# Message stage of a graph network kernel: joined reduces, narrow gathered rows and dense copies

### Which function is being tuned?

```python
W00, W110, W01, W10 = (tpw[:, i * P:(i + 1) * P].reshape(-1, MUL, MUL) for i in range(4))
m0 = ALPHA * (einsum('eu,euw->ew', hs_e * sh0[:, None], W00)
              + INV_SQRT3 * einsum('eui,ei,euw->ew', hv_e, sh1, W110))
m1 = ALPHA * (einsum('eu,ei,euw->ewi', hs_e, sh1, W01)
              + einsum('eui,euw->ewi', hv_e * sh0[:, None, None], W10))
agg = segment_sum(concatenate([m0, m1.reshape(-1, 3 * MUL)], -1), dst, n_atoms) / sqrt(AVG_NEI)
```

### Which lines change?

Each row is gathered 32 wide from `x`, not 48 wide from a padded copy. ScalarE copies its first 8 columns twice into a new buffer `bss`, beside the copy to `hv`; `bsum_end` writes the third part of `bss`, and `product_a` reads `bss` in place of the rows. The columns of the weights are reordered, so that both products of a group lie alike and one reduce of 2304 elements sums them. `row_x` is one reduce and stands ahead of `bsum_end`. The gathers of a half wait for ScalarE's copies of that half in the iteration before, not for products.

```diff
--- before.py
+++ after.py
@@ -29,7 +29,7 @@
 HALFWAY = ITERS // 4
 LAST_T = ITERS * CT
 REST = T - LAST_T
-XW = 3 * MUL + 3 * MUL
+XW = D
 NC = 6
 assert 0 < REST <= GT and ITERS % 2 == 0 and SLOTS % 2 == 0 and D // PIECE == SLOTS
 NJ = 98
@@ -76,7 +76,7 @@
 EPS = 1e-5
 
 
-def build(nc, x, x_wide, x_t, src, src_pe, src_rows, src_pex, src_rowsx, dst, dst_firsts, dst_edges, sh, radial_t, w1, b1, w2, b2, w3, b3, w_self,
+def build(nc, x, x_t, src, src_pe, src_rows, src_pex, src_rowsx, dst, dst_firsts, dst_edges, sh, radial_t, w1, b1, w2, b2, w3, b3, w_self,
           attn, base, nodes, out):
     dst_v = dst.rearrange("(p t) -> p t", p=P)
     dst_rows = dst.rearrange("(r c) -> r c", c=ROW)
@@ -152,6 +152,7 @@
         msgs_f = sb("msgs", [P, 120 * D])
         sums_f = sb("sums", [P, 120 * D])
         prod_f = sb("prod", [P, 2 * 2 * PA])
+        prod = [prod_f[:, 2 * i * PA:(2 * i + 2) * PA] for i in range(2)]
         prod_a = [prod_f[:, 2 * i * PA:(2 * i + 1) * PA] for i in range(2)]
         prod_b = [prod_f[:, (2 * i + 1) * PA:(2 * i + 2) * PA] for i in range(2)]
         idx = sb("idx", [P, 2, CT], I32)
@@ -239,6 +240,7 @@
             early = sb1("early", [P, rows_end + NC * MUL * CT + FIRSTS // 2])
             hid1 = sb1("hid1", [P, HC])
             hv = sb1("hv", [P, 2, HALF * GT, 3 * MUL])
+            bss = sb1("bss", [P, 2, HALF * GT, 3 * MUL])
             bprod = sb1("bprod", [P, HALF * GT, 3, MUL])
             red_0 = sb1("red", [P, NC, MUL, CT])
             tmp = sb1("tmp", [P, 3, MUL, CT])
@@ -482,14 +484,15 @@
 
             def gather_tiles(m, k, all_tiles):
                 for t in range(GT if all_tiles or k % HALF == 0 else GT - 1):
-                    gather(rows[:, k, t, :], x_wide[:, :], idx[:, m, k * GT + t:k * GT + t + 1])\
+                    gather(rows[:, k, t, :], x[:, :], idx[:, m, k * GT + t:k * GT + t + 1])\
                         .then_inc(rows_in[k // HALF], 16)
 
             def gather_again(it, k, m, loads, all_tiles=False):
-                pool.wait_ge(tpw_used, it * SLOTS + k - 1)
                 if k == 0:
                     pool.wait_ge(idx_in[m], loads * 16 + 16)
-                pool.nop(nofuse=True)
+                if k % HALF == 0:
+                    pool.wait_ge(hv_ready, it * 2 + (k // HALF - 1))
+                    pool.nop(nofuse=True)
                 gather_tiles(m, k, all_tiles)
 
             def gather_pair(pair, searching):
@@ -693,7 +696,10 @@
                 act.wait_ge(rows_in[h], rows_until(it) - (16 * (GT - 1) if last else 0))
                 if found:
                     act.wait_ge(x_picked, it * 2 + h - 1)
-                act.activation(hv[:, h, 0:tiles, :], rows[:, slots, :, 3 * MUL:].rearrange("p k t c -> p (k t) c"),
+                act.activation(bss[:, h, 0:tiles, MUL:].rearrange("p t (c u) -> p t c u", c=2),
+                               rows[:, slots, :, 0:MUL].rearrange("p k t u -> p (k t) u").unsqueeze(2)
+                               .to_broadcast([P, tiles, 2, MUL]), ACT.Copy)
+                act.activation(hv[:, h, 0:tiles, :], rows[:, slots, :, MUL:].rearrange("p k t c -> p (k t) c"),
                                ACT.Copy).then_inc(hv_ready, 1)
 
             def one_hot_x(it, m, loads, groups):
@@ -887,7 +893,7 @@
                 return dve.tensor_scalar(temporary, temporary, -ROUND, None, ALU.add)
 
             dve.wait_ge(w3_in, 32)
-            w110 = w3s[:, 0:3 * MUL * MUL].rearrange("p (w u) -> p w u", w=MUL)[:, :, 0:MUL]
+            w110 = w3s[:, 0:MUL * MUL]
             dve.tensor_scalar(w110, w110, 1.0 / 3.0 ** 0.5, None, ALU.mult).then_inc(w3_scaled, 1)
             def find_x_slots():
 
@@ -939,22 +945,24 @@
                     ALU.mult).then_inc(bprod_ready, 1)
 
             def bsum_end(n, h, count=HALF):
-                slots, tiles = slice(h * HALF, h * HALF + count), count * GT
+                tiles = count * GT
                 dve.wait_ge(bprod_ready, n + 1)
-                dve.tensor_reduce(rows[:, slots, :, 0:MUL].rearrange("p k t u -> p (k t) u"),
+                dve.tensor_reduce(bss[:, h, 0:tiles, 0:MUL],
                                   bprod[:, 0:tiles, :, :].rearrange("p t i u -> p t u i"), AX, ALU.add)\
                    .then_inc(b_ready, 1)
 
             def product_a(g, k, b, n):
 
                 w = tpw_v(b)
+                tiles = slice(k % HALF * GT, (k % HALF + 1) * GT)
                 if k % HALF == 0:
                     dve.wait_ge(b_ready, n + 1)
                 dve.wait_ge(tpw_ready, g + 1)
                 dve.tensor_tensor(
-                    prod_a[b].rearrange("p (t w u) -> p t w u", t=GT, w=MUL),
-                    w[:, :, 0:3 * MUL * MUL].rearrange("p t (w u) -> p t w u", w=MUL),
-                    rows[:, k, :, 0:3 * MUL].unsqueeze(2).to_broadcast([P, GT, MUL, 3 * MUL]), ALU.mult)
+                    prod_a[b].rearrange("p (t c w u) -> p t c w u", t=GT, c=3, w=MUL),
+                    w[:, :, 0:3 * MUL * MUL].rearrange("p t (c w u) -> p t c w u", c=3, w=MUL),
+                    bss[:, k // HALF, tiles, :].rearrange("p t (c u) -> p t c u", c=3).unsqueeze(3)
+                    .to_broadcast([P, GT, 3, MUL, MUL]), ALU.mult)
 
             def product_b(k, b):
 
@@ -968,18 +976,13 @@
                     .to_broadcast([P, GT, 3, MUL, MUL]),
                     ALU.mult).then_inc(tpw_used, 1)
 
-            def reduce_a(g, k, m):
+            def reduce(g, k, m):
 
                 tiles = slice(k * GT, (k + 1) * GT)
                 dve.wait_ge(tpw_used, g + 3)
-                dve.tensor_reduce(red[m][:, 0:3, :, tiles].rearrange("p c w t -> p t w c"),
-                                  prod_a[k % 2].rearrange("p (t w c u) -> p t w c u", t=GT, w=MUL, c=3), AX, ALU.add)
-
-            def reduce_b(k, m):
-
-                tiles = slice(k * GT, (k + 1) * GT)
-                return dve.tensor_reduce(red[m][:, 3:NC, :, tiles].rearrange("p i w t -> p t (i w)"),
-                                         prod_b[k % 2].rearrange("p (t i u) -> p t i u", t=GT, u=MUL), AX, ALU.add)
+                return dve.tensor_reduce(red[m][:, :, :, tiles].rearrange("p (q c) w t -> p q t (c w)", q=2),
+                                         prod[k % 2].rearrange("p (q t j u) -> p q t j u", q=2, t=GT, u=MUL),
+                                         AX, ALU.add)
 
             def by_sh1(it, m, tiles):
 
@@ -1058,8 +1061,7 @@
 
                 row = rows[:, h * HALF + HALF - 1, GT - 1, :]
                 dve.wait_ge(foundx_used, it * 2 + h)
-                dve.tensor_reduce(row[:, MUL:2 * MUL], pickedx[:, 0:MUL, :], AX, ALU.add)
-                dve.tensor_reduce(row[:, 2 * MUL:], pickedx, AX, ALU.add).then_inc(x_picked, 1)
+                dve.tensor_reduce(row, pickedx, AX, ALU.add).then_inc(x_picked, 1)
 
             AFTER_A, AFTER_B = (0, None, None, 7), (None, 2, 5, None)
             AFTER_REDUCE_A, AFTER_REDUCE_B = (1, 3, None, 8), (None, 4, 6, None)
@@ -1085,17 +1087,16 @@
                     if k == 1 and behind is None:
                         split_x()
                     finish_step(AFTER_B, k)
-                    reduce_a(g, k, m)
+                    red_k = reduce(g, k, m)
+                    if k == SLOTS - 1:
+                        red_k.then_inc(red_ready, 1)
                     if k % HALF == HALF - 1:
                         bsum(it * 2 + h + 1, it + 1 if h else it, 1 - m if h else m, 1 - h, ahead if h else HALF)
                     finish_step(AFTER_REDUCE_A, k)
+                    if finding and k % HALF == HALF - 1:
+                        row_x(it, h)
                     if k % HALF == HALF - 1:
                         bsum_end(it * 2 + h + 1, 1 - h, ahead if h else HALF)
-                    red_k = reduce_b(k, m)
-                    if k == SLOTS - 1:
-                        red_k.then_inc(red_ready, 1)
-                    if finding and k % HALF == HALF - 1:
-                        row_x(it, h)
                     if finding and k == 0:
                         mask_x(it)
                     finish_step(AFTER_REDUCE_B, k)
@@ -1128,8 +1129,7 @@
             product_b(0, 0)
             for step in range(9):
                 finish(ITERS - 1, 1, CT, step)
-            reduce_a(LAST, 0, 0)
-            reduce_b(0, 0).then_inc(red_ready, 1)
+            reduce(LAST, 0, 0).then_inc(red_ready, 1)
             dve.wait_ge(sums_ready, ITERS - 1)
             for step in range(9):
                 finish(ITERS, 0, REST, step)
@@ -1401,8 +1401,6 @@
     radial_t = radial.reshape(NB, TPAD // GT, GT // 2, 2, P).transpose(3, 0, 1, 2, 4)
     sh = np.zeros((P, TPAD, 4), get["edge_attr_4"].dtype)
     sh[:, 0:T, :] = get["edge_attr_4"].reshape(P, T, 4)
-    x_wide = np.concatenate([np.zeros_like(x[:, 0:MUL]), x[:, 0:MUL], x], axis=1)
-
     edge_tiles = src.reshape(P, BLOCKS, BT)[:, :, GT1:]
     src_rows = np.zeros((BLOCKS + 2, PT, P), src.dtype)
     src_rows[0:BLOCKS] = edge_tiles.transpose(1, 2, 0)
@@ -1415,7 +1413,7 @@
```

(4 more changed lines are left out.)

### What does the profiler show before the change?

How to read it: one execution, slowest core, us unless ns; L and a number is a source line. 1 busy time by engine, 2 the same in 40 slices (tenths; PEclk the granted TensorE clock), 3 DMA queues, 4 the chain that set the end, 5 groups by cost and what they waited for, 6 DMA issues and landing times.

```text
span 7277.2 us, 93450 instructions
## 1 busy us (share of the span) xinstructions
PE 6275.7 (86%) x26126; PEld 5016.5 (69%) x26126; DVE 6504.4 (89%) x11130; ACT 2816.4 (39%) x4982; POOL 5341.0 (73%) x5400
## 2 busy tenths in 40 slices
PE   7888888888888888888882199999999999999990
PEld 5666666665666666665652188888888888888880
DVE  8999999999999999999995288888888888888883
ACT  5666666666666666655550011111111111111110
POOL 7777777777777777777775677777777777777775
PEclk8999999999999999999995599999999999999995
DMA  2222222222222222211112022222222222222221
GB/s 73 49 50 54 50 50 50 54 50 50 49 50 54 51 50 50 48 42 41 41 44 55 16 55 52 53 55 55 50 55 55 50 55 55 52 52 55 55 50 24
DMA packets 318657, 363.23 MB, mean 50 GB/s; under 512 B 157446, under 2 KB 259510, under 8 KB 317962
## 3 DMA queue, kind: packets, MB, share of 16 engines
q0 software_dynamic: 175840, 136.07, 11.9%
q1 hardware_dynamic: 142794, 226.94, 9.2%
HBM read 251.38 MB, written 111.20 MB: 50 GB/s over the span
## 4 chain that ended last, share of the span: by engine, by line
PE 41%; DVE 34%; issue 15%; POOL 8%; DMA 1%; DVEq 0%; ACT 0%; POOLq 0%; SPq 0%; ACTq 0%
PE tpw L660 30%; PE hid L660 10%; DVE prod L963 8%; DVE prod L954 6%; POOL early L475 4%; POOL msgs L475 3%; DVE early L975 2%; DVE early L981 2%; DVE red L981 2%; DVE red L975 2%; DVE early L1062 2%; DVE msgs L1024 2%; POOL starts L479 1%; DVE bprod L936 1%; DVE tmp L987 1%
## 5 line engine op out<-in xcount | busy, mean ns | idle before, releaser
L475 POOL DMA_INDIRECT early<-in_x_wide,idx x2870 | 2777.5, 968 | 915.7 <-issue 812.5
L475 POOL DMA_INDIRECT prod<-table,idx x2125 | 2166.1, 1019 | 813.9 <-issue 651.0
L660 PE MATMUL tpw<-highs,hot 128*128 128x462 f32 x5250 | 1967.5, 375 | 11.6 <-DVE hot L1250 11.6
L660 PE MATMUL tpw<-lows,hot 128*128 128x462 f32 x5250 | 1952.4, 372 | 0.0
L591 PE MATMUL tpw<-w3s,early 128*128 128x256 f32 x6252 | 1726.4, 433 | 241.9 <-DVE prod L963 241.5
L591 PEld LDWEIGHTS tpw<-w3s,early 128*128 128x128 f32 x6252 | 1301.7, 215 | 752.4 <-DVE prod L963 395.1
L660 PEld LDWEIGHTS tpw<-highs,hot 128*128 128x128 f32 x5250 | 991.9, 189 | 141.2 <-issue 11.7
L660 PEld LDWEIGHTS tpw<-lows,hot 128*128 128x128 f32 x5250 | 986.2, 188 | 110.2
L816 ACT ACTIVATE big<-diff 128x25 f32<-128x25 f32 x125 | 28.3, 226 | 2212.7 <-DVE diff L1303 2212.7
L683 ACT ACTIVATE early<-hid,b2s 64x384 f32<-64x384 f32 x1042 | 600.7, 576 | 704.7 <-PE hid L581 697.0
L601 PE MATMUL hid<-x_highs,hotx 128*128 128x448 f32 x1792 | 700.9, 391 | 69.8 <-DVE pickedx L1054 66.0
(11 more groups left out here) (186 smaller groups left out, 7985.0 us busy)
## 6 DMA issues: line engine op xcount, KB each, us to landing
big<-qrows SPq DMA_DIRECT2D x126, 512.0 KB, 4.6
scan<-prod SPq DMA_DIRECT2D x125, 425.0 KB, 2.5
scan<-sums SPq DMA_DIRECT2D x130, 384.0 KB, 2.4
early<-in_x_wide,idx POOLq DMA_INDIRECT x2870
prod<-table,idx POOLq DMA_INDIRECT x2125, 2.4
qbx<-qx SPq DMA_DIRECT2D x131, 128.0 KB, 3.1
early<-in_radial_t SPq DMA_DIRECT2D x262, 48.0 KB
sh<-in_sh SPq DMA_DIRECT2D x131, 48.0 KB
```

The costliest lines, as they stand in the source:

```text
L475: return pool.indirect_dma_start(out=dest, out_offset=None, in_=source, in_offset=bass.IndirectOffsetOnAxis(ap=index, axis=0))
L660: mm = pe.matmul(found[i][:, 0:BC], hot(c)[:, g, at:at + P], split(s, g), start=g == 0 and s == 0, stop=g == NBATCH - 1 and s == SPLITS - 1)
```

### What were the times without the change?

| what | value |
|---|---|
| time, median of 3 runs | 7274.72 us (7274.11 to 7276.74) |
| the profiled execution's own time | 7278.96 us |
| its span | 7277.2 us |
| VectorE (DVE) busy | 6504.4 us, 89% |
| TensorE (PE) busy | 6275.7 us, 86% |
| GpSimd (POOL) busy | 5341.0 us, 73% |
| ScalarE (ACT) busy | 2816.4 us, 39% |
| granted TensorE clock, mean | 0.928 |

### What was predicted before the run?

It took VectorE and GpSimd as both full, with 23 gathers limiting the first 101 iterations. Gains of 10 and 31 us, less a few for handover, summed to 7236 us; it predicted 7232, 8 times in 10 between 7145 and 7262.

### Faster or slower?

Run time went up by 0.69%.

The changed kernel takes 7325.18 us (median, 7323.77 to 7326.98), against 7275.0 us before: the ratio is 1.0069, with a 95% interval of 1.0053 to 1.0085. It is slower by 50 us. The prediction was 7232 us.

The account below looks back on a forecast made before the run.

Parts of the forecast that it names:

- a sum of 7236: Whole kernel: gains of 10 us and 31 us, together 41 us, less a few for the handover, giving 7236 us.
- the 23 gathers bound the first 101 iterations: First 101 iterations: GpSimd issues as many gathers as before, so a new wait for rows leaves 10 us gain in all.
- a gather's pitch (start to start) of 1.27 us: GpSimd row gathers: 1500.9 us for 1179 gathers, 1.27 us each, so 23 make 29.2 us and 22 make 27.9.
- gain 0.1 us: First 101 iterations, with 23 gathers: a gain of only 0.1 us each, 10 us in all.
- GpSimd was as full as VectorE before the change: Where the change acts: VectorE busy 1494.28 of 1500 us, GpSimd's gathers with pauses and row-list gathers 1500.9 us.
- VectorE saves 1.07 us per iteration: VectorE: second small pick removed and reduces joined, 1.07 us per iteration, 140 us over 130 iterations if VectorE alone set the pace.
- not 31: Last 29 iterations, with 22 gathers: nearly the full 1.07 us gained each, 31 us in all.
- The fixed 140 ns of an operation: VectorE reduces: about 140 ns fixed cost, from two picks' durations, saved by joining in each of four groups.
- The rival of the prediction: Gathers run behind ScalarE's copies, each of 130 iterations loses 0.4 us, ending at 7327 us; any slower result got 0.05.
- the narrow rows make no gather cheaper: GpSimd gathers: 2,000-byte rows take 945 ns against 965 for 192-byte rows, so narrower rows should save nothing.
- the early release takes away no wait: GpSimd gathers: freeing rows early removes waits that hardly exist; all but 21.9 of 348.9 us pauses are fixed gaps.

### Why was the prediction wrong?

The prediction said faster, 7232 us, on a sum of 7236. The kernel became slower, by 50 us. The main cause is that GpSimd's gathers stall behind VectorE's operations with two SBUF operands, and that under the changed order and pace of VectorE these stalls rose from 0.46 to 1.14 us per iteration. The 23 gathers of an iteration then take GpSimd 29.8 us, where VectorE alone had set 29.2. In the changed kernel, replacing three of these operations by reduces of nearly equal length gave 7235.9 us in place of 7325, and leaving out one gather of 23 gave 7222.9 us. With VectorE's two savings and the new order of its operations undone, the stalls were at 0.46 us again and the time at 7275.15 us. Order and pace were not separated in a kernel that has the savings.

- **Right: after the change the 23 gathers bound the first 101 iterations.** VectorE's idle time there went from 6 us in 1500 to 53 us in 1400, GpSimd's stayed at its fixed pauses, and without the gather of long rows the iterations ran at 28.76 us.
- **Wrong, and the step that failed: a gather's pitch (start to start) of 1.27 us was taken as fixed, so that those iterations would still gain 0.1 us.** No working was given for the 0.1. The pitch is 1.248 us plus stalls, and the stalls depend on where gathers fall among VectorE's operations. It rose to 1.298 us, and the iterations lost 0.58 us each, 58 us in place of a gain of 10. The reading that GpSimd was as full as VectorE before the change was wrong too: it had 29.17 - 28.7 = 0.5 us per iteration to spare, which the stalls just filled. With the same three operations replaced, the kernel before gained only 8 us.
- **Wrong in size: VectorE saves 1.07 us per iteration.** It saved 0.38 us, 29.14 to 28.76 in the last 29 iterations, which have 22 gathers. They gained 29 x 0.38 = 11 us together and not 31. The fixed 140 ns of an operation were read from durations, but the next operation starts some 80 ns before the last one ends. The timeline of VectorE before:

```profile
2012.98 1.35 DVE L975 TENSOR_REDUCE early<-prod 128x144 f32<-128x1152 f32 x1
2014.24 0.45 DVE L936 TENSOR_TENSOR bprod<-hv,sh 128x288 f32<-128x288 f32 x1
...
2016.93 0.26 DVE L1061 TENSOR_REDUCE early<-pickedx 128x8 f32<-128x112 f32 x1
2017.11 0.61 DVE L1062 TENSOR_REDUCE early<-pickedx 128x32 f32<-128x448 f32 x1
```

  and after:

```profile
2007.11 0.49 DVE L950 TENSOR_REDUCE bss<-bprod 128x96 f32<-128x288 f32 x1
...
2007.72 1.36 DVE L961 TENSOR_TENSOR prod<-tpw,bss 128x1152 f32<-128x1152 f32 x1
...
2017.93 2.55 DVE L983 TENSOR_REDUCE red<-prod 128x288 f32<-128x2304 f32 x1
...
2020.40 0.45 DVE L942 TENSOR_TENSOR bprod<-hv,sh 128x288 f32<-128x288 f32 x1
```

  From start to start a reduce of 1152 elements cost 1.26 us and the joined one of 2304 costs 2.47, which saves 0.05 per group and not 0.14. The small pick cost 0.18, twice, and not 0.26. Together that is 0.56 us. Once per iteration a product now follows `bsum_end` (the reduce into `bss`) directly. It starts 0.61 us after it, where an operation that doesn't need its result starts after 0.4, which takes 0.2 back. With the joined reduce and the saved pick undone, moving the other pick (`row_x`) back between `bsum_end` and the product took the kernel from 7302.96 to 7275.15 us.
- **The rival of the prediction came to 7327 us by luck.** It let the gathers run behind ScalarE's copies, at a loss of 0.4 us in each of 130 iterations. With the products releasing them as before, the changed kernel still took 7331.58 us, and the loss was 0.58 us in about 100 iterations, while the last 29 gained.
- **Right: the narrow rows make no gather cheaper, and the early release takes away no wait.** With VectorE's work and order restored and both left in place, the kernel took 7275.15 us, against 7276.53 before.

Lateness of the gathers does not reach VectorE by its own wait for rows. ScalarE stands waiting for rows, and the sums and then the radial loads come late behind it. TensorE idles up to 5.2 us at a time (2.9 before the change), and in the iteration looked at its granted clock was 0.58 of full over the next 7 us. VectorE waits 42 us in 1400 for the one-hot matmuls, for which it had no wait before.

Three things stay open. Whether another order of VectorE's operations would let 23 gathers pass at 28.8 us with all arithmetic kept was not tried. The share of the falling clock in the loss was not measured by itself. And no run shows why the stalls settled at just GpSimd's spare time before the change and not after it, when 0.1 us was left.

### What carries over to other kernels?

Two engines that are full at the same period need not both be limits: compare the repeat of an undisturbed instruction (1.248 us here) with the mean (1.27), since what lies between may be stalls that only fill spare time, or stalls that will grow. Before making VectorE faster beside software gathers, count its operations with two SBUF operands and see what slack the gathers have. Price an operation by the distance from its start to the next one's start, not by its duration. Where VectorE sets the pace, keep one independent operation between a short result and the operation that needs it.

### What did the runs show of the hardware that was not expected?

- A gather on GpSimd took 944 ns, at most 961, unless a VectorE operation with two SBUF operands was running 0.13 us after its start. Then it lasted 1188 ns on average in the changed kernel, and up to 1722. Its bytes did not matter: the shortest times of 128, 192 and 2,000-byte rows lie within 4 ns of each other (940, 938 and 942 ns).
- Where GpSimd had time to spare, the stalls filled it. With 22 gathers of 1.003 us and 0.305 us of pause, GpSimd repeats after 28.8 us, VectorE's period, though unstalled gathers would need only 27.5 us. With 23 it was so in the kernel before, and in the changed kernel with VectorE's two savings undone (0.7 us of stalls, 29.4 - 28.7 us to spare).
- More work on VectorE made the changed kernel faster: 7302.96 us with two savings undone, against 7325.18.
